# Swin-style attention block, eight cores: the value projection spread over four array regions, its banks and evictions rearranged

## The diff under test

Each call of `project_v` still makes the same sixteen products. The second four windows of each half-chunk now go to the opposite partitions and to a second bank, so that all four 64x64 regions take part, and every chunk of v uses half of bank 0 and half of bank 1. ScalarE empties a chunk with four instructions of 64x256 elements in place of two of 64x512. The fourth attention projection goes to bank 5 and not to bank 0. In TensorE's list the first chunk of v moves behind the fourth attention projection, and the first guard product moves ahead of the second chunk of v, and waits before its second half for the last residual. On ScalarE the second chunk of v is emptied ahead of the second norm's squares, not behind them.

```diff
-        v_banks = (stat_bank, stat_bank, stat_bank, proj_bank)
+        v_banks = (proj_bank, stat_bank)
+        proj_banks = (proj_bank, proj_bank, proj_bank, g_bank + 1)
...
             def project_v(g, k):
                 if k:
                     pe.wait_ge(S["v_ready"], 4 * g + k)
-                if g and k == 3:
+                if g and k > 1:
                     pe.wait_ge(S["var_ready"], second_norm(g - 1))
-                for w8 in range(8):
-                    for s, h in halves():
-                        last = mm(ps[h, v_banks[k], 64 * w8:64 * w8 + 64], z1[h, 8 * k + w8, :], w_v[h, :],
-                                  start=True, stop=True)
+                elif g:
+                    pe.wait_ge(S["x1_ready"], 4 * g - 1)
+                for w4 in range(4):
+                    for cross in range(2):
+                        for s, h in halves():
+                            last = mm(ps[(upper, lower)[s ^ cross], v_banks[cross], 64 * w4:64 * w4 + 64],
+                                      z1[h, 8 * k + 4 * cross + w4, :], w_v[h, :], start=True, stop=True)
                 last.then_inc(S["v_mm"], 1)
...
                 for s in range(2):
+                    if n == 0 and g and s:
+                        pe.wait_ge(S["x1_ready"], 4 * g)
...
                     pe.wait_ge(S["o_ready"], OCTS * T + o + 1)
-                    if o:
+                    if o == OCTS - 1:
+                        pe.wait_ge(S["exp_done"], 16 * T + 16)
+                    elif o:
                         pe.wait_ge(S["x1_ready"], 4 * T + o)
...
-                    mm(ps[:, proj_bank, :], w_p, o_sb[:, o % 2, :], start=True, stop=True).then_inc(S["proj_mm"], 1)
+                    mm(ps[:, proj_banks[o], :], w_p, o_sb[:, o % 2, :], start=True, stop=True).then_inc(S["proj_mm"], 1)
...
                 project(2)
                 if more:
-                    project_v(T + 1, 0)
                     project_qk(T + 1, 1)
                 project(3)
                 if more:
+                    project_v(T + 1, 0)
+                    guard(T + 1, 0, 0)
                     project_v(T + 1, 1)
-                    guard(T + 1, 0, 0)
...
                 if more:
                     guard(g, 1, 0)
+                if more:
+                    pe.wait_ge(S["v_ready"], 4 * g + 2)
                 norm_stats(second_norm(T), proj_bank)
...
             def take_v(g, k):
                 act.wait_ge(S["v_mm"], 4 * g + k + 1)
-                for s, h in halves():
-                    last = actf(v[h, 8 * k:8 * k + 8, :, s, 0:HD].rearrange("p w j d -> p (w j) d"),
-                                ps[h, v_banks[k], :].rearrange("p (w d) -> p w d", d=HD), ACT.Copy)
+                for cross in range(2):
+                    for s, h in halves():
+                        w0 = 8 * k + 4 * cross
+                        last = actf(v[h, w0:w0 + 4, :, s, 0:HD].rearrange("p w j d -> p (w j) d"),
+                                    ps[(upper, lower)[s ^ cross], v_banks[cross], 0:HALF_BANK].rearrange(
+                                        "p (w d) -> p w d", d=HD), ACT.Copy)
                 last.then_inc(S["v_ready"], 1)
...
                 if more:
                     take_qk(g, 0)
+                    take_qk(g, 1)
                     take_v(g, 0)
-                    take_qk(g, 1)
+                    take_v(g, 1)
                 for c in range(NCH):
                     square("mean2", T, c)
                 if more:
-                    take_v(g, 1)
                     for k in (2, 3):
                         take_qk(g, k)
                         take_v(g, k)
...
-                                ps[:, proj_bank, :].rearrange("p (w r c) -> p w r c", w=8, r=WS),
+                                ps[:, proj_banks[q], :].rearrange("p (w r c) -> p w r c", w=8, r=WS),
```

## The program it belongs to

```python
# per core: x (64, 256, 256) float32; WS = 8, NH = 4, DIM = 64, HID = 256
xn = _layernorm(x_hw, norm1_g, norm1_b)
win = windows_of_8x8(xn)                      # (windows, 64 tokens, 64)
qkv = win @ qkv_w + qkv_b
q, k, v = heads(qkv)                          # v is the value projection
attn = softmax(q @ k.T * hd ** -0.5 + bias)
out = (attn @ v) @ proj_w + proj_b            # the attention projection
x_hw = x_hw + unwindow(out)
ffn = gelu(_layernorm(x_hw, norm2_g, norm2_b) @ ffn_w1 + ffn_b1) @ ffn_w2 + ffn_w2_b
x_hw = x_hw + ffn + depthwise_conv3x3(x_hw)
# a second layer: a 3x3 filter whose taps depend on the image's mean
```

## The kernel as it stood

| what | before |
|---|---|
| measured time, median of 3 | 1254.46 us (1253.35 to 1368.7) |
| the profiled execution: its own time, its span | 1253.2 us, 1251.4 us |
| TensorE busy | 1105.3 us, 88% |
| VectorE busy | 990.5 us, 79% |
| ScalarE busy | 788.9 us, 63% |
| GpSimd busy | 275.1 us, 22% |
| mean granted TensorE clock of the cores | 0.955 to 0.963 |
| value projection on TensorE (L555), busy | 74.5 us, 2048 matmul records |
| its evictions on ScalarE (L876), busy | 75.6 us, 128 of 591 ns |

### Profiler output for the unedited kernel

The page is one execution under the profiler, slowest core; times in us unless marked ns, Lnnn a source line. Parts: engine busy times, 40 slices in busy tenths (PEclk is TensorE's granted clock), DMA queues, the critical chain, the costliest instruction groups (busy, mean ns, idle before and its releaser), DMA issues.

```text
span 1251.4 us, 38470 instructions; the slowest of 8 cores (1244.8 to 1251.4 us)
## 1 busy us (share of the span) xinstructions
PE 1105.3 (88%) x16954; PEld 534.8 (43%) x16954; DVE 990.5 (79%) x1444; ACT 788.9 (63%) x1218; POOL 275.1 (22%) x139
## 2 busy tenths in 40 slices
PE   4889999999989999999999999999999998539872
PEld 2453535354544445453535353535363535113321
DVE  6357888888888888988888888888888888677642
ACT  1537576767767676767675758575767674427654
POOL 5102223232323232323130405040413120200000
PEclk9889999999999999999999999999999999669987
DMA  3001010101010101010201010101011000669995
GB/s 94 3 2 38 3 36 33 35 37 36 23 49 4 69 3 70 3 70 2 70 3 70 3 70 2 71 2 61 12 39 33 36 3 36 149 123 228 273 257 152
DMA packets 47513, 72.06 MB, mean 58 GB/s; under 512 B 8620, under 2 KB 43124, under 8 KB 43380
## 3 DMA queue, kind: packets, MB, share of 16 engines
q1 hardware_dynamic: 44172, 52.79, 15.9%
q10 hardware_dynamic: 3176, 16.81, 3.3%
HBM read 34.84 MB, written 33.62 MB: 55 GB/s over the span
## 4 chain that ended last, share of the span: by engine, by line
PE 67%; DVE 17%; SPq 4%; issue 4%; ACT 2%; DMA 2%; POOL 1%; ACTq 0%; DVEq 0%
PE ps L639 10%; PE ps L723 9%; PE ps L710 9%; PE ps L618 6%; PE ps L605 5%; PE ps L654 4%; DVE mx L1155 4%; PE ps L571 4%; PE ps L542 4%; SPq L373 3%; PE ps L498 3%; PE ps L555 3%; DVE f L1173 3%; PE ps L506 3%; PE ps L577 3%
## 5 line engine op out<-in xcount | busy, mean ns | idle before, releaser
L417 POOL TENSOR_TENSOR rstd<-var,half_neg 128x32 f32<-128x32 f32 x32 | 201.2, 6287 | 795.9 <-DVE var L1134 795.9
L938 ACT ACTIVATE rows_in<-ps 128x512 f32<-128x512 f32 x256 | 132.2, 602 | 113.6 <-PE ps L618 113.4
L984 ACT ACTIVATE rows_in<-ps,hidden 128x512 f32<-128x512 f32 x256 | 156.0, 688 | 71.6 <-PE ps L710 71.6
L1155 DVE TENSOR_REDUCE mx<-ps 128x8 bf16<-128x512 f32 x256 | 162.7, 683 | 42.7 <-PE ps L577 42.7
L1173 DVE SCALAR_TENSOR_TENSOR f<-x,channels,f 128x1024 f32<-128x1024 f32 x128 | 163.0, 1281 | 10.5 <-ACT f L958 4.9
L1173 DVE SCALAR_TENSOR_TENSOR rows_in<-rows_in,channels 128x1024 f32<-128x1024 f32 x128 | 164.0, 1281 | 6.3
L710 PE MATMUL ps<-z,w 64*128 64x512 f32 x512 | 134.2, 634 | 9.6 <-DVE z L1227 8.6
L866 ACT ACTIVATE rows_in<-ps,vecs,qmask 128x512 f32<-128x512 f32 x128 | 99.6, 778 | 67.3 <-PE ps L542 66.4
L639 PEld LDWEIGHTS ps<-rows_in,v 128*64 128x64 f32 x4096 | 124.6, 138 | 22.9 <-issue 22.1
L639 PE MATMUL ps<-rows_in,v 128*64 128x64 f32 x4096 | 133.5, 223 | 0.4 <-DVE z L1276 0.4
L723 PE MATMUL ps<-rows_in,hidden 128*64 128x512 f32 x512 | 123.8, 605 | 0.0
(11 more groups left out here) (193 smaller groups left out, 1530.5 us busy)
## 6 DMA issues: line engine op xcount, KB each, us to landing
rows_out<-in_x SPq DMA_DIRECT2D x16, 1024.0 KB, 5.8
out<-rows_out SPq DMA_DIRECT2D x56, 192.0 KB
rows_in<-y_scratch SPq DMA_DIRECT2D x10, 1024.0 KB, 10.5
y_scratch<-f ACTq DMA_DIRECT2D x8, 1024.0 KB, 4.3
y_scratch<-rows_in ACTq DMA_DIRECT2D x7, 1024.0 KB, 4.3
rows_in<-y_scratch SPq DMA_DIRECT2D x3, 896.0 KB, 15.4
rows_in<-y_scratch SPq DMA_DIRECT2D x3, 768.0 KB, 17.1
max_rows<-mx_t SPq DMA_DIRECT2D x124, 4.0 KB, 1.7
```

The costliest lines, as they stand in the source:

```text
L417: return tt(rstd[:], var[:], half_neg[:], ALU.pow).then_inc(S[signal], 1)
L938: actf(prob[:, o % 2, b, :], ps[:, s_bank + b, :], ACT.Exp).then_inc(S["exp_done"], 1)
L984: actf(hid[:, k % 2, j, :], ps[:, f_banks[j], :], ACT.Gelu, bias=b_1[:, j // 2:j // 2 + 1]).then_inc(S["gelu_done"], 1)
L1155: V.tensor_reduce(mx[:].rearrange("p (a c) -> p a c", c=32)[:, 2 * (j % 2):2 * (j % 2) + 2, c0:c0 + 4], ps[:, guard_bank(k, j // 2) + j % ...
```

## Timing with the edit

The edit hardly moved the run time (+0.42%).

The changed kernel takes 1259.6 us, median of 5 runs (1257.6 to 1260.82), against 1254.46 us before, also of 5: a ratio of 1.0042 with a 95% interval of 1.0027 to 1.0057. It is slower by about 5 us. The profiled execution took 1257.6 us with a span of 1255.8 us. (One run of before took 1368.7 us; the ratios leave out such disturbed runs, in which the cores of a die run at a lower clock.)

The account below looks back on a forecast made before the run. TensorE is busy 88% of the span, but other engines were taken to bound the value projections' two stretches. 16 tiles x 0 to 0.3 us, about 2 us gained, gave 1252.5 us, range 1246 to 1257.5.

Parts of the forecast that it names:

- A call falls from 1.15 to about 0.6 us, a ceiling of 35 us: Value projections on TensorE: four regions instead of two save 0.55 us in each of 64 calls, at most 35 us.
- Nothing of it lies on the path for the last two chunks, as GpSimd's latency does not shrink: Last two value-projection calls, ahead of the second norm's spread: TensorE waits 1.16 us there anyway, so their saving gains nothing.
- The 41.7 us of waiting: TensorE's wait ahead of the second norm's spread over the run, said to be mostly for VectorE's turned roots.
- The first two chunks bring 0 to 0.3 us a tile: First two value-projection calls, around the fourth attention projection: 0 to 0.3 us gained in each of 16 tiles.
- ScalarE's four evictions take about as long as the two and have slack: Emptying a chunk of v on ScalarE: four evictions should take about as long as two, with slack; no cost counted.
- The saved time turns into idle time: Last two value-projection calls: the time TensorE saves becomes waiting ahead of the second norm's spread, with no gain.
- the sum: Total expected gain: 16 tiles x 0 to 0.3 us, so 0 to 5 us, about 2 us with the first tile.
- The strongest way to the other side: Second v call waits for the first's four evictions, delaying centring and squares 0.3 us in 15 tiles: 1259 us; no chance of its own.

## Review

### Why the prediction was wrong

The forecast was 1252.5 us with a range of 1246 to 1257.5 us, a gain of some 2 us; the kernel took 1259.6 us. The main cause is TensorE's clock. The value projections of the third and fourth chunk became 0.57 us shorter each ahead of a wait for the second norm's roots, and the time saved became idle time there: TensorE was busy for 3.18 of 5 us in place of 3.86. The granted clock then fell to 1.2 GHz in 54 stretches over the eight profiled cores, where it had in 6. Such a stretch, called a fall below, mostly made a tile about 1.1 us longer, and up to 2.1 us where it lasted longer. With the products of these two chunks made twice the changed kernel took 1254.59 us with 19 falls. With the change made on these two chunks alone the kernel took 1266.52 us with 67 falls, and 1254.99 us with 5 falls when their products were made twice. This is the late chunks' part. With the change on the first two chunks and the moved order alone there are 30 falls as well, and they just use up what that half gains (1253.78 us against 1253.57); TensorE is no thinner there (4.02 of 5 us), and why the clock falls in that kernel stays open.

- **A call falls from 1.15 to about 0.6 us, a ceiling of 35 us.** Right. From the start of a call to the next start it is 0.51 us where it was 1.08, some 36 us over 64 calls. The Trainium skill, page "TensorEngine Tiling (Array Packing)", part "Theoretical Speedup", allows up to a factor of two for each dimension of at most 64; the step from two to four regions gave 2.1, slightly more.
- **Nothing of it lies on the path for the last two chunks, as GpSimd's latency does not shrink.** Right as far as it went: with these two changed alone the tile at full clock still took 64.8 us. The 41.7 us of waiting that it names are of the whole run; in the main loop this wait is 16.8 us, 15 times up to 1.2 us.
- **The first two chunks bring 0 to 0.3 us a tile.** Right, 0.2 us: the tile at full clock went from 64.8 to 64.6 us, also with these two chunks and the moved order alone.
- **ScalarE's four evictions take about as long as the two and have slack.** Half wrong. A chunk takes 1.54 us to empty and not 1.20. With the evictions of the late chunks split in the kernel before, the time was 1253.07 us, no loss. But together with shorter products they hold up the emptying of q and k, and TensorE waits 0.86 us for that ahead of the last guard products. It is a new wait; with products halved and the old evictions it is 0.5 us.
- **The saved time turns into idle time, and that is the end of it.** This is the step that failed. Idle time off the path was taken to be free, and the sum has no term for the granted clock, which it takes to stay at 1.00. Whether a stretch in which TensorE already waited 1.16 and 0.56 us could bear to be thinner was not asked. In the kernel before, with half of the products of the third and fourth chunk left out and banks, order and evictions as they were, the time was 1269.59 us with 14 falls on every core: less work on TensorE alone made it 16 us slower. In the changed kernel the falls cost the slowest core 7.7 us more than before, against 3.3 us gained.
- **The strongest way to the other side: the second v call waits for the evictions of the first and pushes the centring back, 1259 us.** The number came true by luck, and the reason did not. The wait is there, 0.31 us a tile, and the centring starts 0.3 us later in the tile (58.3 us behind the last start of GpSimd's power, not 58.0). But nothing behind it is later for that: with the first two chunks and the moved order alone the kernel took 1253.78 us, and no tile at full clock is longer than before.

The account closes within a microsecond. Over 14 tile intervals of the slowest core 3.3 us are gained in tile length at full clock and 7.7 us more are lost to falls. 4.4 us net stand beside the same 4.4 us between the spans of the two profiled cores, and 5 us between the medians.

Left open is which tile is hit. The waits are the same in every tile of a kernel, and yet the changed kernel's clock fell in only six to eight of a core's 15 tiles. With the late chunks alone changed it fell in 14 of 15 on three cores, and on the other five, after one early fall, only in the last three to six. The 14 falls of its slowest core against 8, and tiles of 64.8 in place of 64.6 us at full clock, are also why this half of the change alone is 7 us slower than the whole one. What decides where the clock falls is not shown by these runs. Whether the waits can be filled with work that is wanted was not tried.

### What to carry to other kernels

Where TensorE waits once a tile for a latency that it can't shorten, making it faster just ahead of that wait can have a price (16 us here, for half of two projections left out): look at the granted clock of the stretch behind the wait, and at how dense the stretch ahead of it is, before you call idle time free. A dense stretch is no proof that the clock stays, though: it also fell behind 4.02 busy of 5 us. Judge such a change by the length of tiles at full clock and the number of half-clock stretches separately, since here they moved in opposite directions. A kernel in which the same products are made twice, so that only TensorE's load changes, is a cheap test of whether the clock is the cause.

### What was not expected of the hardware

- Making the value projections of two chunks a second time made kernels faster: 1266.52 to 1254.99 us with only these chunks changed, and 1259.6 to 1254.59 us with the whole change.
- No single long pause was needed for a fall. In the changed kernel the longest of TensorE's waits in the stretch were 0.86, 0.96 and 0.56 us, with work between them; the clock was at 0.53 behind them. The Trainium skill, page "TensorE: Matmul & The Clock Gate", part "HAM oscillation", tells of a kernel that falls at every wait of its loop; here the change on the late chunks alone did so in 14 of 15 tiles on three of eight cores, and the whole change on none.
- With only the late chunks changed, two cores that ran the same program in the same execution differed by 12.7 us (1264.1 and 1251.4 us), with 14 falls on the one and 4 on the other.
- A ScalarE copy of 64x256 took 377 ns and one of 64x512 took 591 ns, so four of the small ones take 1.54 us where two of the large take 1.20.
